# Whole-bank expert matmuls in a fused layer, and moments two chunks ahead in two other layers

## What was changed

In the fused layer `down` computes the four token tiles of an expert in one go, where it computed two and two, two slots apart. It waits for all four sums of the expert before, and VectorE adds the tiles one and two slots later (the last expert's both in slot 2). In the first layer and the Haar layer a new loop, `steps_ahead`, takes the moments of chunk c+2 after normalising chunk c+1; the wait for weights in the first layer, and the weight set-up of the Haar layer, come after the first two moments.

```diff
@@ -166,6 +166,18 @@
     step(NC - 1, 1, False)
 
 
+def steps_ahead(eng, first, step):
+
+
+    first()
+    step(0, 0)
+    with eng.Fori(0, 2) as it:
+        for k in range(2):
+            step(2 * it + 1 + k, (1 + k) % 2)
+    for c in range(5, NC):
+        step(c, c % 2)
+
+
 def tile_of(core, c):
     return lambda i: core.xt[:, c * CT + i, :]
 
@@ -220,6 +232,8 @@
                     norm.normalise(ve, c, k, tile_of(core, c), lambda i: xn[:, k, i, PAD:], xn_ready)
 
                 def update(c, k):
+                    if isinstance(c, int) and c == 0:
+                        core.wait_weights(ve, "l0c")
                     ve.wait_ge(xn_ready, CT * c + CT)
                     ve.wait_ge(conv_ready, c + 1)
                     for h in range(2):
@@ -230,16 +244,17 @@
 
                 def first():
                     moments(0, 0)
+                    moments(1, 1)
                     normalise(0, 0)
 
-                def step(c, k, more):
-                    if more:
-                        moments(c + 1, 1 - k)
+                def step(c, k):
+                    if has(c, 1):
                         normalise(c + 1, 1 - k)
+                    if has(c, 2):
+                        moments(c + 2, k)
                     update(c, k)
 
-                core.wait_weights(ve, "l0c")
-                steps(ve, first, step)
+                steps_ahead(ve, first, step)
 
             @block.tensor
             def _(pe):
@@ -737,7 +752,7 @@
                     norm_f.normalise(ve, c, k, tile_of(core, c), lambda i: fxn[:, i, :], fxn_ready)
 
                 def add_experts(c, k, e, h):
-                    ve.wait_ge(fy_ready, 2 * E * c + 2 * e + h + 1)
+                    ve.wait_ge(fy_ready, E * c + e + 1)
                     if e == 0:
                         have(ve, "yb", c, 1)
                     else:
@@ -765,10 +780,11 @@
                             flow_in(c + 1, 0)
                         if u == 22 and has(c, 3):
                             router.route(ve, c + 3, 1 - k, logits, logits_ready, [0])
-                        if u in (0, 2) and has(c, 1):
-                            add_experts(c + 1, 1 - k, E - 1, u // 2)
-                        if u >= 4 and u % 2 == 0 and has(c, 2):
-                            add_experts(c + 2, k, u // 4 - 1, u % 4 // 2)
+                        if u == 2 and has(c, 1):
+                            add_experts(c + 1, 1 - k, E - 1, 0)
+                            add_experts(c + 1, 1 - k, E - 1, 1)
+                        if u >= 6 and u % 4 >= 2 and has(c, 2):
+                            add_experts(c + 2, k, u // 4 - 1, u % 4 - 2)
                         if u == 3 and has(c):
                             make_over(c, 1)
                         if u == 3 and has(c, 1):
@@ -1055,10 +1071,10 @@
                     nc.tensor.matmul(h_bank[:], w["l0f_w1"][:, e, f * P:(f + 1) * P], fxc[:, k, :], start=True, stop=True
                                      ).then_inc(h_ready, 1)
 
-                def down(c, e, h):
+                def down(c, e):
                     pe.wait_ge(hidden_ready, TILES * c + FT * e + FT)
-                    wait_reuse(pe, added, CT * (E * c + e) + 2 * h)
-                    for i in (2 * h, 2 * h + 1):
+                    wait_reuse(pe, added, CT * (E * c + e))
+                    for i in range(CT):
                         for f in range(FT):
                             mm = nc.tensor.matmul(fy_bank[:, i * P:(i + 1) * P], hidden[:, (FT * e + f) % 4, i * P:(i + 1) * P],
                                                   w["l0f_w2"][:, e, f, :], start=(f == 0), stop=(f == FT - 1))
@@ -1076,7 +1092,7 @@
                         if u == 0 and has(c):
                             project_dt(c, k, 1)
                         if u == 1 and has(c, 1):
-                            down(c + 1, E - 1, 1)
+                            down(c + 1, E - 1)
                         if u in (2, 8, 19) and has(c):
                             project_bc(c, k, {2: 1, 8: 2, 19: 3}[u], 0)
                         if u in (3, 9) and has(c):
@@ -1113,10 +1129,8 @@
                             up(c + 2, k, u // 2 + 1)
                         if u == 30 and has(c, 3):
                             up(c + 3, 1 - k, 0)
-                        if u % 4 == 3 and has(c, 2):
-                            down(c + 2, u // 4, 0)
                         if u % 4 == 1 and u > 1 and has(c, 2):
-                            down(c + 2, u // 4 - 1, 1)
+                            down(c + 2, u // 4 - 1)
 
                 loop_of_steps(pe, step)
 
@@ -1171,10 +1185,11 @@
 
             @block.vector
             def _(ve):
-                core.wait_weights(ve, layer)
-                nc.vector.tensor_scalar(half_b2[:], fc2_b[:], 0.5, None, ALU.mult).then_inc(setup, 1)
-                ve.wait_ge(w_up_ready, 1)
-                nc.vector.tensor_copy(w_up[:], sums[:]).then_inc(setup, 1)
+                def set_up():
+                    core.wait_weights(ve, layer)
+                    nc.vector.tensor_scalar(half_b2[:], fc2_b[:], 0.5, None, ALU.mult).then_inc(setup, 1)
+                    ve.wait_ge(w_up_ready, 1)
+                    nc.vector.tensor_copy(w_up[:], sums[:]).then_inc(setup, 1)
 
                 def moments(c, k):
                     norm.moments_of(ve, c, k, tile_of(core, c))
@@ -1196,18 +1211,23 @@
                     nc.vector.tensor_tensor(chunk, chunk, turn[k][:].rearrange("p (t c) -> p t c", t=CT), ALU.add
                                             ).then_inc(x_done, 1)
 
-                def prepare(c, k):
-                    moments(c, k)
-                    normalise(c, k)
-                    add_input(c, k)
-
-                def step(c, k, more):
-                    if more:
-                        prepare(c + 1, 1 - k)
+                def first():
+                    moments(0, 0)
+                    moments(1, 1)
+                    set_up()
+                    normalise(0, 0)
+                    add_input(0, 0)
+
+                def step(c, k):
+                    if has(c, 1):
+                        normalise(c + 1, 1 - k)
+                        add_input(c + 1, 1 - k)
+                    if has(c, 2):
+                        moments(c + 2, k)
                     if not is_first(c):
                         add_change(c - 1, 1 - k)
 
-                steps(ve, lambda: prepare(0, 0), step)
+                steps_ahead(ve, first, step)
                 add_change(NC - 1, 1)
 
             @block.scalar
```

## The program it belongs to

```python
# L0 conv: dilated convolution along the channels, 3 taps
taps = jnp.stack([jax.lax.dynamic_slice_in_dim(xp, k * DILATION, T, axis=1) for k in range(K)], axis=0)
y = jnp.einsum('kbtfc,fock->btfo', taps, W) + b
# L0 ffn: 8 experts, top 2, all computed and weighted by combine
h = jax.nn.relu(jnp.einsum('td,edf->etf', xf, w1) + b1[:, None, :])
y = jnp.einsum('etf,efd->etd', h, w2) + b2[:, None, :]
out = jnp.einsum('etd,te->td', y, combine)
# L1 conv: mamba; per step h = exp(d_t*A)*h + (d_t*u_t)*B_t, y = sum(h*C_t)
# L1 ffn: Haar transform, the low band through two matmuls with a gelu
ll_up = _interp_linear_last(ll, c)
h = jax.nn.gelu(jnp.einsum('bfc,hc->bfh', ll_up, fc1_w) + fc1_b, approximate=False)
ll_new = jnp.einsum('bfh,oh->bfo', h, fc2_w) + fc2_b
```

## Where the time went without the edit

| | before |
|---|---|
| time, median of 3 (lowest to highest) | 1303.38 us (1302.78 to 1305.39) |
| time of the profiled execution | 1301.25 us |
| its span | 1299.4 us |
| VectorE busy | 1008.9 us (78%) |
| TensorE matmul busy | 1013.6 us (78%) |
| ScalarE busy | 587.5 us (45%) |
| GpSimd busy | 521.8 us (40%) |
| granted TensorE clock, mean | 0.851 of full speed |
| `down` matmuls, L1063: 1,024, mean | 302 ns |
| `up` matmuls, L1055: 256, mean | 704 ns |
| `add_experts`, L747: 256, mean | 336 ns |

### One profiled run, no edit

One profiled execution on the slowest core, in us unless ns is written; L12 is line 12 of the kernel. 1 busy time (PEld: TensorE's weight loads), 2 busy tenths in 40 slices (PEclk: granted clock), 3 DMA queues, 4 the chain that ended last, 5 costly groups with the idle time before them and its releaser, 6 DMA issues. The chain is left out here.

```text
span 1299.4 us, 16779 instructions
## 1 busy us (share of the span) xinstructions
PE 1013.6 (78%) x4346; PEld 587.8 (45%) x4346; DVE 1008.9 (78%) x2454; ACT 587.5 (45%) x962; POOL 521.8 (40%) x433
## 2 busy tenths in 40 slices
PE   5599878788888878788795574547778589999996
PEld 3355433443434334444342211126656356666665
DVE  5543589989989889999988878845578878777863
ACT  0034546545465464464474454313315245555552
POOL 1101265655656555655655666521240123222200
PEclk9789989888888888898797756558958879999998
DMA  6000587887878779878879899922000000000000
GB/s 192 4 1 1 131 207 185 206 196 181 209 176 211 180 170 209 201 177 204 201 192 221 203 223 239 235 48 89 0 1 1 0 1 1 9 9 8 16 9 17
DMA packets 50759, 154.80 MB, mean 119 GB/s; under 512 B 10370, under 2 KB 12260, under 8 KB 50428
## 3 DMA queue, kind: packets, MB, share of 16 engines
q1 hardware_dynamic: 45904, 149.84, 47.8%
q10 hardware_dynamic: 4780, 4.13, 1.0%
HBM read 143.46 MB, written 10.49 MB: 118 GB/s over the span
## 5 line engine op out<-in xcount | busy, mean ns | idle before, releaser
L597 POOL TENSOR_TENSOR l1c_read<-l1c_state,l1c_c 128x512 f32<-128x512 f32 x256 | 329.5, 1289 | 296.1 <-DVE l1c_state L729 290.8
L729 DVE TENSOR_TENSOR_SCAN l1c_state<-l_dec_bank,l1c_inflow 128x512 f32<-128x512 f32 x256 | 310.3, 1212 | 9.7 <-ACT l_dec_bank L869 9.0
L869 ACT ACTIVATE l_dec_bank<-l1c_lanes,l1c_a_neg 128x510 f32<-128x510 f32 x256 | 175.9, 688 | 208.0 <-DMA l1c_lanes<-scratch 107.0
L1063 PEld LDWEIGHTS l_fy_bank<-w_l0f_w,l0f_hidden 128*128 128x128 f32 x1024 | 138.9, 208 | 124.2 <-issue 75.3
L722 DVE TENSOR_TENSOR l1c_inflow<-l1c_lanes,l_b_bank 128x512 f32<-128x512 f32 x256 | 172.2, 673 | 28.0 <-DMA l1c_lanes<-scratch 20.0
L1063 PE MATMUL l_fy_bank<-w_l0f_w,l0f_hidden 128*128 128x128 f32 x1024 | 157.6, 302 | 43.3 <-DVE xt L747 43.2
L1055 PE MATMUL l_h_bank<-l0f_xc,w_l0f_w 128*128 128x512 f32 x256 | 158.4, 704 | 19.8 <-ACT l0f_hidden L887 19.6
L747 DVE SCALAR_TENSOR_TENSOR xt<-l_fy_bank,l0f_combine,xt 128x128 f32<-128x128 f32 (+1 forms) x256 | 75.7, 336 | 60.6 <-PE l_fy_bank L1063 60.1
L1790 DVE SCALAR_TENSOR_TENSOR xt<-l_y_bank,l3c_combine,xt 128x128 f32<-128x128 f32 (+1 forms) x256 | 72.0, 344 | 50.4 <-PE l_y_bank L1966 48.9
L992 PE MATMUL l_y_bank<-l1c_read,l1c_fold 128*32 128x512 f32 x512 | 87.9, 767 | 28.0 <-POOL l1c_read L597 28.0
L887 ACT ACTIVATE l0f_hidden<-l_h_bank,w_l0f_b 128x512 f32<-128x512 f32 x128 | 86.7, 677 | 50.4 <-PE l_h_bank L1055 50.3
(11 more groups left out here) (257 smaller groups left out, 1672.5 us busy)
## 6 DMA issues: line engine op xcount, KB each, us to landing
l1c_lanes<-scratch SPq DMA_DIRECT2D x256, 512.0 KB, 6.6
scratch<-l1c_delta SPq DMA_DIRECT2D x16, 512.0 KB, 3.1
xt<-in_x SPq DMA_DIRECT2D x8, 256.0 KB, 5.8
w_l0f_w<-in_l0f_w ACTq DMA_DIRECT2D x2, 1024.0 KB
out<-xt SPq DMA_DIRECT2D x8, 256.0 KB, 2.0
w_l3c_w<-in_l3c_w SPq DMA_DIRECT2D x3, 512.0 KB, 4.3
w_l1f_fc<-in_l1f_fc ACTq DMA_DIRECT2D x2, 256.0 KB, 2.8
w_l2c_fuse<-in_l2c_fuse SPq DMA_DIRECT2D x2, 256.0 KB, 2.9
```

Of the source, the lines that this page charges most:

```text
L597: nc.gpsimd.tensor_tensor(read[:, u % READS, :], state[:, u % STATES, :], c_all[:, group(u) % 2, :], ALU.mult).then_inc(read_done, 1)
L729: nc.vector.tensor_tensor_scan(state[:, u % STATES, :], dec_bank[u % 2][:], inflow[:, u % DEEP, :], 0.0, ALU.mult, ALU.add).then_inc(state ...
L869: nc.scalar.activation(images(dec_bank[u % 2][:]), images(lanes[:, u % RING, 0, :]), ACT.Exp, scale=a_neg[:, j:j + 1]).then_inc(decay_read ...
L1063: mm = nc.tensor.matmul(fy_bank[:, i * P:(i + 1) * P], hidden[:, (FT * e + f) % 4, i * P:(i + 1) * P], w["l0f_w2"][:, e, f, :], start=(f = ...
```

## Expected

VectorE was taken to bound the first layer and the scans, a nearly full TensorE the fused layer before them, with the Haar layer's TensorE loop unknown. 1303.4 - 7 - 7 + 11 - 13 gave about 1287 us, range 1270 to 1307.

## Measured

The kernel now needs 0.98% more time.

The changed kernel takes 1319.29 us (median of 11 runs, 1310.98 to 1324.34) against 1303.94 us for the kernel before beside it (11 runs, 1296.74 to 1315.58): 1.0098 times as long, 95% interval 1.007 to 1.0125, so slower by about 13 us. The profiled execution took 1319.29 us, its span is 1317.5 us, and the mean granted clock is 0.851, as before.

A forecast was written before the change was run, and what follows sets the result against it.

The forecast's parts named there:

- First layer, 7 us less forecast: First layer: VectorE's 1.19 us wait per chunk for GpSimd's moments is filled, about 7 us less over chunks but the first.
- Haar layer, 7 us less forecast: Haar layer: moments leave the loop through TensorE and ScalarE, about 1 us a chunk plus a little at the start.
- the unknown: Haar layer: the loop through TensorE, whose effect on the forecast 7 us gain was left open.
- Ahead of the first scan, 11 us more forecast: Fused layer, sixteen experts: one gap behind an up pair stays empty, about 0.9 us idle; some filled by projections; 11 us more.
- Under the scans, 13 us less forecast: Scans: VectorE's 14.2 us of waits for half a down mostly go, as sums come a slot later; 13 us less.
- The prediction's own way to the slower side: Under the scans: empty gap delays TensorE 0.3 us in each of 48 experts, about 1315 us; slower given 0.19.

## Afterwards

### Why the prediction was wrong

The forecast was 1287 us, 16 us faster, with 1307 us as its upper bound; the changed kernel takes 1319.29 us, about 13 us slower than the kernel before. The main cause of the slower time is the whole `down` ahead of the first scan: with `down` put back into halves and only the moments kept two chunks ahead, the kernel took 1294.66 us against 1306.18 us, and with halves only for the experts ahead of the first scan it took 1303.38 us. A second bank for `up` ahead of the scans, with `down` left whole, brought the stretch before the first scan from 121.1 us to 99.8 us and the kernel to 1297.3 us. This cost was forecast. What failed is the gain that was to outweigh it: 13 us under the scans, where there was none. Two more misses add to it, the Haar layer and the last layer. Point by point:

- First layer, 7 us less forecast: the mechanism was right. VectorE's waits for GpSimd fell from 9.5 us in 8 times to 1.5 us in 5, and the layer's end came 8.0 us earlier. Of that, 1.1 us is an earlier start, as the wait for weights now comes behind the first moments; the forecast had not counted it.
- Haar layer, 7 us less forecast: too large. The moments did leave VectorE's loop, and its waits for GpSimd fell from 9.0 us to 1.3 us. But another loop, through TensorE and ScalarE over one chunk, already took the same 5.90 us, and VectorE's waits for the turned change rose from 14.4 us to 22.7 us. Only the start gained, 1.9 us: the weight set-up, in which VectorE waited 2.08 us for TensorE, now comes behind the moments without a wait. The forecast had named that loop as the unknown and yet counted 1 us a chunk.
- Ahead of the first scan, 11 us more forecast: the mechanism was right. One gap behind an `up` pair stays empty while ScalarE empties the single bank of the `up` matmuls (0.78 us of idle time, 0.9 us forecast): an expert took 4.55 us instead of 3.84 us. In the profiled run the stretch cost 15.0 us. Over three profiles with the whole `down` and one bank (121.1, 118.1 and 117.1 us) and three with halves there (106.1, 108.1 and 105.8 us) it is 118.8 - 106.7 = 12.1 us. TensorE's idle time is 28.4 to 28.6 us in the first three and 18.5 to 18.8 us in the others, so about 10 us of the 12 are idle time. The rest is TensorE's busy time, at a granted clock of 0.84 to 0.88 against 0.87 to 0.89, which the forecast had not counted.
- Under the scans, 13 us less forecast: this step failed. Its reason was that the sums now come a slot later than the matmuls. They already did: for the first expert of a step, the halves of `down` in slots 3 and 5 had their sums in slots 4 and 6, and the whole `down` in slot 5 has them in slots 6 and 7. So the first sum has no more room than before, and it waits for 16 matmuls instead of 8. VectorE's waits for a sum went from 16 waits (15.4 us) to 6 longer ones (12.5 us). And the scans' waits for their decays, which ScalarE makes, rose from 5.2 us to 11.4 us: ScalarE copies the mamba's output `y` only when TensorE has transposed it, and in its order a tile of the experts' hidden layer and a decay stand behind that copy. All of VectorE's idle time in six steps was 43.9 us before and 46.1 us after. TensorE did wait less for the sums (39.4 us before, 5.3 us after) but more for the `up` bank (15.1 us before, 44.4 us after), and VectorE gained from neither. First to last scan took 699.3 to 708.7 us in five profiles with the whole `down` there, mean 704.1 us, and 700.1 and 703.4 us with halves. A cost or gain of 2 us is not settled by this; a gain of 13 us is ruled out. That the decays come later with the whole `down` is shown (8.8 to 11.4 us of waits in five profiles with it, 5.2 and 4.9 us without); which position in TensorE's order transposes `y` later was not tried.
- Not in the forecast: 6.6 us in the last layer, whose code is untouched. At one turn of its loop VectorE stood 3.28 us and then 1.38 us without a wait on any engine, TensorE then idled 3.40 us, and its clock fell. With 16 idle instructions added to VectorE's stream the pause was gone, the last layer took 279.9 us instead of 286.6 us, and the kernel took 1311.03 us instead of 1318.08 us.

By these numbers the change is -8.0 + 12.1 + 2 - 1.9 + 6.6, about 11 us slower, where the 2 us under the scans are the unsettled difference of the means; the interval of the ratio is 9 to 16 us. The prediction's own way to the slower side, 1315 us by an empty gap that delays TensorE under the scans too, came near the time by luck. TensorE's waits for the `up` bank did grow there, but the stretch became about 2 us longer and not 14; the load of instructions in the last layer and the gain that the Haar layer did not give filled the sum instead.

### What to carry to other kernels

A lump of matmuls that costs little in a stage bound by another engine (here about 2 us under the scans, not clear of noise) can be wrong for the stage where TensorE is full: look at each stage that shares the code, here the fill as well as the steady part. Before a wait is counted as gain, check in the code before that the slack is new, and look what waits next on the engine that is freed, and whether a loop through other engines already has the same period. When a stretch with unchanged code changes its length, compare the two traces instruction by instruction for the one place where they part, and take the effect of code placement out before judging the edit itself.

### What the runs showed of the hardware

The pause at a loop turn depends on where the loop lies: with 16 more instructions ahead of it, it went, and the instruction queue moved 48 packets instead of 53 (0.39 MB instead of 0.43 MB). Three of its packets fall within the 7 us around the pause, and none there in the kernel with the 16 instructions. The Trainium skill, page "Runtime: NRT & Kernel Launch", section "Instruction fetch mechanics", says that a taken branch to code outside of what the sequencer holds must first have it loaded by DMA; the trace agrees, with 3.1 us from the branch to the next instruction. The two pauses on VectorE (3.28 + 1.38 us) stand where it otherwise waits 1.80 us for TensorE, and put it back by about 3.0 us; by the end of the layer that had become 6.7 us against the kernel with the 16 instructions. For while TensorE's granted clock was down at 0.50 (1.2 GHz) behind its gap of 3.40 us, a pair of matmuls took 2.02 us instead of 1.02 us.

An idle PSUM bank was worth more than the halves: with two banks for the `up` matmuls ahead of the first scan and a whole `down`, that stretch is 6.3 us shorter than in the kernel before (106.1 - 99.8). This kernel still had the pause in its last layer (286.4 us); the two remedies together were not tried.
